# Half-precision gate matmuls ahead of the first transposes in a fused GNN, linear-attention and mixture-of-experts layer

## Chip, cores and metric

The kernel runs on one core of a Trainium2 chip. The time is device microseconds of one launch, and lower is better. A core has TensorE (PE, and PEld for its weight loads), VectorE (DVE), ScalarE (ACT), GpSimd (POOL) and SyncE (SP), which issues most of the DMAs.

## The reference

For 1250 rows of 1024 numbers: a layer norm, then a graph attention layer and a linear attention added to the input, then a mixture of experts on the result. The change touches the last part only, the choice of two of eight experts and what each row's output is weighted with:

```python
logits = xn @ Wg + bg
vals, idx = jax.lax.top_k(logits, K)                    # K = 2 of E = 8
topk_w = jax.nn.softmax(vals, axis=-1)
...
a = xf @ W1a_e + b1a_e
b = xf @ W1b_e + b1b_e
y = jax.nn.silu(a) * b @ W2_e + b2_e
return (acc + w_e[:, None] * y, None)
```

## The kernel before

All tiles have 128 partitions. The large matrix products are made of half-precision parts: each operand is split in a high and a low half, and `split_mm` (L287) issues three matmuls of 512 columns for the four products (L291, L292, L294). Engines are programmed apart and wait for each other's semaphores; each works its own list in the order in which it is written. Nothing reorders it.

The last stage works in *slots*. After routing, the 2500 pairs of row and expert are sorted by expert into at most 27 slots of 128 rows, each slot for one expert; here 23 are used. Three things are made by one-hot matrices. `oh_row` (128x128 for each of 20 pairs of choice and row tile, half precision, DVE L1696) says at which row of its slot a token stands. `oh_tile` (128x28, L1689 and L1693) says in which slot, times the token's number; 20 matmuls of `oh_row` and `oh_tile` (L1194) give the list of tokens of each slot, which VectorE turns to integers in `slot_sb` and `slot_out` (L1699, L1700). `oh_gate` (128x28, single precision, L1709 and L1713) says in which slot, times the softmax weight `wts`; 20 matmuls of it with `oh_row_f`, a single-precision copy of `oh_row` made by GpSimd (L649), give `gate`, the weight of each row of each slot (L1247). A single-precision matmul is recorded as two passes.

For each slot GpSimd gathers the rows from DRAM by an indirect DMA (`gather`, L634), TensorE turns them (`turn_g`, 8 transposes, L1210), ScalarE and VectorE evict a high and a low half (`xgt_high` L868, `xgt_low` L1726), `up` multiplies by the expert's first two matrices into banks 2 and 3 of PSUM, VectorE and ScalarE make `hid` (L1752, L886, L1756), `turn_hid` (L1218) and `down` follow, and VectorE adds bias, weights by `gate` and adds to the rows read back from the output (`y_out`, L1738 and L1741). Weights of the next expert arrive by SyncE's DMAs (`load_expert`, L450 to L453) in the buffers `est`, and are split by ScalarE (L340) and VectorE (L346) into `ew`.

Around the change each engine's order is:

- DVE: one-hots, `slot_sb`, `slot_out`, the softmax weights (L1703 to L1706), `oh_gate`, `xgt_low(0)`, copy of `gate` (L1766), the low halves of the last four weight chunks of expert 0 (L346).
- PE: the 20 list matmuls, `turn_g(0)`, the gate matmuls (L1247), then expert 0's `up(0)`.
- POOL: wait for both lists, load of the number of used slots to a register (L626), gathers 0 and 1, the copy `oh_row_f` (L649), gather 2, which waits for `turn_g(0)`.
- SP: the last two chunks of expert 0 (L491), which wait for DVE's L346 on the chunks whose buffers they take; biases of expert 0 (L437 to L439); expert 1, whose chunk 4 also waits for the gates, since `oh_row_f` and `oh_gate` lie in its buffers.

A helper, `link`, makes each small DVE operation signal and the next one wait for it:

```python
def link(ins):
    state["n"] += 1
    assert state["n"] <= per
    ins.then_inc(s, 1)
    dve.wait_ge(s, state["r"] * per + state["n"])
```

Of the kernel before, what the change touches and what calls it, by code (L numbers as in the profile page):

```python
# [38 lines left out]
BIG = 1024.0  # L39

# [5 lines left out]
def build(nc, x, src_t, dst_t, dst_rows, W, a, wqkv, wproj, bproj, ln_w, Wg, bg, W1a, b1a, W1b, b1b, W2, b2, out):  # L46
# [25 lines left out]
    with ExitStack() as ctx:  # L72
        def sb(name, shape, dt):
            return ctx.enter_context(nc.sbuf_tensor(name, shape, dt))

        def sem(name):
            return ctx.enter_context(nc.semaphore(name))
# [64 lines left out]
        gate = sb("gate", [P, SLOTS + 1], F32)  # L142

# [12 lines left out]
        def at(name, kb, shape, dt):  # L156
            return nc.alloc_sbuf_tensor_at(name, shape, dt, offset=base + int(kb * KB))
# [56 lines left out]
        oh_row_f = at("oh_row_f", 52, [P, TOPK * NT, P], F32)  # L214
        oh_gate = at("oh_gate", 62, [P, TOPK * NT, SLOTS + 1], F32)
# [43 lines left out]
        acc_ld = sem("acc_ld"); rowf_ready = sem("rowf_ready"); ohg_ready = sem("ohg_ready"); gate_mm = sem("gate_mm")  # L259
# [246 lines left out]
        def _(pool):  # L506
# [115 lines left out]
            pool.wait_ge(slots_ready, 2)  # L622
# [3 lines left out]
            used = pool.value_load(toti[0:1, 2, NE - 1:NE], min_val=NE, max_val=SLOTS)  # L626
# [21 lines left out]
            pool.wait_ge(place_ready, TOPK * NT)  # L648
            pool.tensor_copy(oh_row_f[:, :, :], oh_row[:, :, :]).then_inc(rowf_ready, 1)  # L649
# [281 lines left out]
        def _(pe):  # L931
# [311 lines left out]
            turn_g(0)  # L1243
            pe.wait_ge(rowf_ready, 1)
            pe.wait_ge(ohg_ready, 1)
            for q in range(TOPK * NT):
                mm = pe.matmul(ps[:, 6, 0:SLOTS + 1], oh_row_f[:, q, :], oh_gate[:, q, :], start=(q == 0), stop=(q == TOPK * NT - 1),  # L1247
                               skip_group_check=True)
            mm.then_inc(gate_mm, 1)

# [34 lines left out]
        def _(dve):  # L1285
# [375 lines left out]
            start, link = chain(dve_r, 30)  # L1661
# [25 lines left out]
            tiles_k = oh_tile[:, :, :].rearrange("p (k t) s -> p k t s", k=TOPK)  # L1687
            for k in range(TOPK):
                ins = dve.tensor_tensor(tiles_k[:, k, :, :], iota_s[:, :].unsqueeze(1).to_broadcast([P, NT, SLOTS + 1]),  # L1689
                                        tile_f[:, k, :].to_broadcast([P, NT, SLOTS + 1]), ALU.is_equal)  # L1690
            link(ins)
            for k in range(TOPK):
                ins = dve.tensor_tensor(tiles_k[:, k, :, :], tiles_k[:, k, :, :], tok[:, :].to_broadcast([P, NT, SLOTS + 1]), ALU.mult)  # L1693
# [13 lines left out]
            gates_k = oh_gate[:, :, :].rearrange("p (k t) s -> p k t s", k=TOPK)  # L1707
            for k in range(TOPK):
                ins = dve.tensor_tensor(gates_k[:, k, :, :], iota_s[:, :].unsqueeze(1).to_broadcast([P, NT, SLOTS + 1]),  # L1709
                                        tile_f[:, k, :].to_broadcast([P, NT, SLOTS + 1]), ALU.is_equal)  # L1710
            link(ins)
            for k in range(TOPK):
                ins = dve.tensor_tensor(gates_k[:, k, :, :], gates_k[:, k, :, :], wts[:, k, :].to_broadcast([P, NT, SLOTS + 1]), ALU.mult)  # L1713
# [9 lines left out]
            def xgt_low(s):  # L1723
                for b in range(2):
                    dve.wait_ge(xgt_hi, 2 * s + b + 1)
                    dve.scalar_tensor_tensor(xgt[1][:, 4 * b:4 * b + 4, :], ps[:, b, :].rearrange("p (k n) -> p k n", k=4), F_UP,  # L1726
                                             xgt[0][:, 4 * b:4 * b + 4, :], ALU.mult, ALU.subtract).then_inc(xgt_done, 1)
# [35 lines left out]

            xgt_low(0)
            dve.wait_ge(gate_mm, 1)
            link(dve.tensor_copy(gate[:, :], ps[:, 6, 0:SLOTS + 1]))  # L1766
# [74 lines left out]
```

## Time and profile before

| | us |
|---|---|
| median of 3 runs | 1260.53 |
| lowest and highest run | 1255.82, 1260.95 |
| the profiled execution | 1261.12 |
| its span | 1259.6 |
| TensorE busy | 1193.1 |
| VectorE busy | 789.6 |
| ScalarE busy | 379.0 |
| GpSimd busy | 204.1 |

All rows below are of the one profiled execution, with times from the start of its span. A busy time is the length of the instructions, an "idle before" the time that the engine stood still ahead of one, with the releaser that ended it behind an arrow. Matmuls overlap, so TensorE's speed is read from the distance between the starts of two instructions and not from the length of one.

### The profile page before, as it was taken

Reading aid. Unit: us, or ns where it says so; the run is one execution under the profiler, and the core shown is the slowest. Engines: PE = TensorE matmul, PEld = TensorE weight load, DVE = VectorE, ACT = ScalarE, POOL = GpSimd, SP = SyncE. Lnnn points to the kernel's source line nnn. Section 1 sums busy time; section 2 is a strip of 40 time slices with the busy share of each in tenths; the row PEclk is TensorE's granted clock in tenths of the full one; section 3 lists DMA queues with packets and bytes.
Section 4 is the critical chain, followed back from the end, with each engine's and each line's share of the span. In section 5 each row is a group of like instructions: output and inputs, shape, how many; then the busy total and the mean of one; then the engine's idle time right before and its main releaser. Section 6 shows DMA issues by size and latency. Waiting matters only on the chain.

```text
span 1259.6 us, 19624 instructions
## 1 busy us (share of the span) xinstructions
PE 1193.1 (95%) x6503; PEld 627.0 (50%) x6504; DVE 789.6 (63%) x1351; ACT 379.0 (30%) x553; POOL 204.1 (16%) x180
## 2 busy tenths in 40 slices
PE   6999999999998999999999999678999999999994
PEld 3444565566654544444444555454444444444552
DVE  6874676637753599948786454546764756647532
ACT  5522232213222122313353222216242442414310
POOL 3400000001000243310000000011332222323310
PEclk9999999999998999999999999759999999999998
DMA  7311121212121234314344454239956748566221
GB/s 245 121 30 54 45 66 58 66 33 74 49 70 31 75 114 142 126 70 110 83 123 134 167 166 151 97 102 381 326 197 240 244 165 287 208 223 206 84 96 51
DMA packets 85451, 167.20 MB, mean 133 GB/s; under 512 B 31354, under 2 KB 32170, under 8 KB 85392
## 3 DMA queue, kind: packets, MB, share of 16 engines
q1 hardware_dynamic: 49648, 113.19, 26.9%
q0 software_dynamic: 13984, 48.00, 11.3%
q10 hardware_dynamic: 21760, 5.25, 2.2%
q8 instruction: 34, 0.56, 0.2%
q14 instruction: 25, 0.20, 0.1%
HBM read 128.76 MB, written 34.22 MB: 129 GB/s over the span
## 4 chain that ended last, share of the span: by engine, by line
PE 76%; DMA 8%; DVE 7%; issue 4%; ACT 2%; POOL 1%; ACTq 1%; DVEq 0%; POOLq 0%
PE ps L291 23%; PE ps L292 22%; PE ps L294 22%; DMA xg<-xf_scratch,slot_sb 5%; PE ps L1002 3%; DMA acc<-out,slot_sb 2%; PE ps L1167 1%; PE ps L1210 1%; DVE acc L1741 1%; POOL xg L634 1%; DVE y_sb L1738 1%; PE ps L1157 1%; PE ps L1055 1%; PE ps L1247 1%; DVE ew L346 1%
## 5 line engine op out<-in xcount | busy, mean ns | idle before, releaser
L291 PE MATMUL ps<-w,xt 128*128 128x512 f16 x480 | 183.3, 382 | 1.9 <-DVE q_s L1588 1.9
L292 PE MATMUL ps<-w,xt 128*128 128x512 f16 x480 | 182.9, 381 | 0.0
L294 PE MATMUL ps<-w,xt 128*128 128x512 f16 x480 | 182.9, 381 | 0.0
L291 PE MATMUL ps<-ew,xgt 128*128 128x512 f16 x368 | 140.7, 382 | 0.0
L292 PE MATMUL ps<-ew,xgt 128*128 128x512 f16 x368 | 140.7, 382 | 0.0
L294 PE MATMUL ps<-ew,xgt 128*128 128x512 f16 x368 | 109.9, 380 | 0.0
L634 POOL DMA_INDIRECT xg<-xf_scratch,slot_sb x23 | 56.4, 2453 | 312.0 <-issue 283.9
L886 ACT ACTIVATE ga<-ga 128x512 f32<-128x512 f32 x23 | 14.5, 630 | 218.8 <-DVE ga L1752 218.8
L294 PEld LDWEIGHTS ps<-w,xt 128*128 (+1 forms) x480 | 47.2, 98 | 57.5 <-issue 1.6
L291 PE MATMUL ps<-h,adj 128*128 128x512 f16 x200 | 75.3, 377 | 0.2
L292 PE MATMUL ps<-h,adj 128*128 128x512 f16 x200 | 75.5, 378 | 0.0
L291 PEld LDWEIGHTS ps<-w,xt 128*128 (+1 forms) x480 | 47.3, 98 | 54.5 <-issue 4.5
L291 PE MATMUL ps<-ew,hidt 128*128 128x512 f16 x184 | 70.4, 383 | 3.1 <-DVE hidt L1731 3.1
L1752 DVE SCALAR_TENSOR_TENSOR ga<-ps,eb 128x512 f32<-128x512 f32 x23 | 15.8, 689 | 91.5 <-PE ps L294 91.5
L292 PEld LDWEIGHTS ps<-w,xt 128*128 (+1 forms) x480 | 47.3, 99 | 51.4 <-issue 1.1
L578 POOL DMA_DIRECT2D cnt_scratch<-cnt_sb x27 | 20.9, 773 | 308.9 <-ACT cnt_sb L733 308.9
L292 PE MATMUL ps<-ew,hidt 128*128 128x512 f16 x184 | 70.5, 383 | 0.0
L346 DVE SCALAR_TENSOR_TENSOR ew<-est,lnw_up,ew 128x1024 f16<-128x1024 f32 x56 | 68.6, 1277 | 0.1
L643 POOL DMA_INDIRECT out<-acc,slot_out x23 | 26.8, 1166 | 248.0 <-DVE acc L1741 236.0
L291 PE MATMUL ps<-xt,w 128*128 128x512 f16 (+1 forms) x192 | 65.8, 342 | 0.1
L292 PE MATMUL ps<-xt,w 128*128 128x512 f16 (+1 forms) x192 | 61.5, 342 | 0.0
L292 PE MATMUL ps<-m,qt 128*128 128x512 f16 x160 | 60.6, 379 | 0.0
(272 smaller groups left out, 2263.5 us busy)
## 6 DMA issues: line engine op xcount, KB each, us to landing
est<-in_W1a SPq DMA_DIRECT2D x64, 256.0 KB, 6.5
est<-in_W1b SPq DMA_DIRECT2D x64, 256.0 KB, 7.7
est<-in_W SPq DMA_DIRECT2D x32, 512.0 KB
stage<-in_wqkv SPq DMA_DIRECT2D x48, 256.0 KB, 2.8
cnt<-cnt_scratch POOLq DMA_DIRECT2D x10, 640.0 KB, 5.3
cnt_scratch<-cnt_sb POOLq DMA_DIRECT2D x26, 240.0 KB, 2.7
x_in<-in_x SPq DMA_DIRECT2D x10, 512.0 KB, 4.4
x<-in_x SPq DMA_DIRECT2D x10, 512.0 KB, 3.3
```

Of the source, the lines that this page charges most:

```text
L291: pe.matmul(o, lhs[0], rhs[n][0], start=first, stop=False, skip_group_check=True)
L292: pe.matmul(o, lhs[0], rhs[n][1], start=False, stop=False, skip_group_check=True)
L294: mm = pe.matmul(o, lhs[1], rhs[n][0], start=False, stop=last, skip_group_check=True)
L346: dve.scalar_tensor_tensor(ew[slot][1][:, c, :], est[s][:, :], lnw_up[:, c:c + 1] if c < KD else W_UP, ew[slot][0][:, c, :], ALU.mult, ALU ...
L578: pool.dma_start(cnt_block(PACK * b, n), cnt_sb[b % 2][:, 0:n, :]).then_inc(cnt_st[b % 2], 16)
L634: pool.indirect_dma_start(out=(xg_second if s == 1 else xg)[:, :], out_offset=None, in_=xf_dram, in_offset=rows_at(s)).then_inc(xg_second_ ...
L643: pool.indirect_dma_start(out=out, out_offset=bass.IndirectOffsetOnAxis(ap=slot_out[:, s:s + 1], axis=0), in_=acc[:, :], in_offset=None, b ...
L886: act.activation(ga[:, :], ga[:, :], ACT.Silu).then_inc(silu_done, 1)
L1002: mm = pe.matmul(ps[:, 7, j * COLS:(j + 1) * COLS], lhs_w[r][:, q, :], rhs_w[r][:, q, :], start=(j == 0 and q == 0), stop=(q == GROUP - 1) ...
L1055: mm = pe.transpose(ps[:, 6, k * P:(k + 1) * P], k_exp[c % 2][:, (4 * b + k) * P:(4 * b + k + 1) * P], ident[:, :])
L1157: mm = pe.transpose(ps[:, 4 + b, k * P:(k + 1) * P], xfm[u][:, (4 * b + k) * P:(4 * b + k + 1) * P], ident[:, :])
L1752: dve.scalar_tensor_tensor(g[:, :], ps[:, 2 + b, :], 1.0 / (F_UP * W_UP), eb[slot][:, b * F:(b + 1) * F], ALU.mult, ALU.add).then_inc(ab_d ...
```

## The change

- `oh_row_f` and GpSimd's copy that made it are gone. The gate matmuls take `oh_row` in half precision.
- The weight is multiplied by 2^15 and split in three half-precision parts, each rest being multiplied by 2^11 (five dependent operations on 128x20 in place of none). `oh_gate` holds three one-hot matrices times the three parts, 84 columns, in half precision; six products on VectorE in place of a comparison for each choice and a product for each choice.
- The one-hot by slot is kept unmultiplied in `oh_one` and serves `oh_tile` and `oh_gate`.
- The gate matmuls stand ahead of `turn_g(0)` in TensorE's list. Four small operations on VectorE add the three sums to `gate`, ahead of `xgt_low(0)`; before, one copy stood behind it.
- GpSimd waits for `slot_sb` alone and issues gathers 0 and 1 at once; the wait for `slot_out` and the register load come behind them.
- The new tiles lie elsewhere; SyncE's waits are as before.

```diff
-        oh_row_f = at("oh_row_f", 52, [P, TOPK * NT, P], F32)
-        oh_gate = at("oh_gate", 62, [P, TOPK * NT, SLOTS + 1], F32)
+        oh_one = at("oh_one", 127.25, [P, TOPK * NT, SLOTS + 1], F16)
+        oh_gate = at("oh_gate", 128.5, [P, TOPK * NT, PARTS, SLOTS + 1], F16)
...
-            pool.wait_ge(slots_ready, 2)
             for u in range(2):
                 pool.wait_ge(xf_st[u], 16 * (NT // 2 + 1))
                 pool.wait_ge(x2_st[u], 16 * (NT // 2 + 1))
-            used = pool.value_load(toti[0:1, 2, NE - 1:NE], min_val=NE, max_val=SLOTS)
+            pool.wait_ge(slots_ready, 1)
...
             gather(0)
             gather(1)
-            pool.wait_ge(place_ready, TOPK * NT)
-            pool.tensor_copy(oh_row_f[:, :, :], oh_row[:, :, :]).then_inc(rowf_ready, 1)
+            pool.wait_ge(slots_ready, 2)
+            used = pool.value_load(toti[0:1, 2, NE - 1:NE], min_val=NE, max_val=SLOTS)
             gather(2)
...
-            turn_g(0)
-            pe.wait_ge(rowf_ready, 1)
             pe.wait_ge(ohg_ready, 1)
             for q in range(TOPK * NT):
-                mm = pe.matmul(ps[:, 6, 0:SLOTS + 1], oh_row_f[:, q, :], oh_gate[:, q, :], start=(q == 0), stop=(q == TOPK * NT - 1),
-                               skip_group_check=True)
+                mm = pe.matmul(ps[:, 6, 0:PARTS * (SLOTS + 1)], oh_row[:, q, :], oh_gate[:, q, :, :].rearrange("p a s -> p (a s)"), start=(q == 0),
+                               stop=(q == TOPK * NT - 1), skip_group_check=True)
             mm.then_inc(gate_mm, 1)
+            turn_g(0)
...
-            gates_k = oh_gate[:, :, :].rearrange("p (k t) s -> p k t s", k=TOPK)
-            for k in range(TOPK):
-                ins = dve.tensor_tensor(gates_k[:, k, :, :], iota_s[:, :].unsqueeze(1).to_broadcast([P, NT, SLOTS + 1]),
-                                        tile_f[:, k, :].to_broadcast([P, NT, SLOTS + 1]), ALU.is_equal)
-            link(ins)
-            for k in range(TOPK):
-                ins = dve.tensor_tensor(gates_k[:, k, :, :], gates_k[:, k, :, :], wts[:, k, :].to_broadcast([P, NT, SLOTS + 1]), ALU.mult)
+            link(dve.tensor_scalar(wpart[:, :, :, 0], wts[:, :, :], S_UP, None, ALU.mult))
+            link(dve.scalar_tensor_tensor(wrest[:, 0, :, :], wts[:, :, :], S_UP, wpart[:, :, :, 0], ALU.mult, ALU.subtract))
+            link(dve.tensor_scalar(wpart[:, :, :, 1], wrest[:, 0, :, :], P_UP, None, ALU.mult))
+            link(dve.scalar_tensor_tensor(wrest[:, 1, :, :], wrest[:, 0, :, :], P_UP, wpart[:, :, :, 1], ALU.mult, ALU.subtract))
+            link(dve.tensor_scalar(wpart[:, :, :, 2], wrest[:, 1, :, :], P_UP, None, ALU.mult))
+            for q in range(PARTS):
+                for k in range(TOPK):
+                    ins = dve.tensor_tensor(oh_gate[:, NT * k:NT * k + NT, q, :], ones_k[:, k, :, :],
+                                            wpart[:, k, :, q].to_broadcast([P, NT, SLOTS + 1]), ALU.mult)
             ins.then_inc(ohg_ready, 1)
...
+            dve.wait_ge(gate_mm, 1)
+            sums = [ps[:, 6, q * (SLOTS + 1):(q + 1) * (SLOTS + 1)] for q in range(PARTS)]
+            link(dve.tensor_scalar(gate_sum[:, 0, :], sums[2], 1.0 / P_UP, None, ALU.mult))
+            link(dve.tensor_tensor(gate_sum[:, 1, :], gate_sum[:, 0, :], sums[1], ALU.add))
+            link(dve.scalar_tensor_tensor(gate_sum[:, 0, :], gate_sum[:, 1, :], 1.0 / P_UP, sums[0], ALU.mult, ALU.add))
+            link(dve.tensor_scalar(gate[:, :], gate_sum[:, 0, :], 1.0 / S_UP, None, ALU.mult))
             xgt_low(0)
-            dve.wait_ge(gate_mm, 1)
-            link(dve.tensor_copy(gate[:, :], ps[:, 6, 0:SLOTS + 1]))
```

TensorE's list behind the list matmuls, before:

```order
L1194 MATMUL ps<-oh_tile,oh_row 128x28 [waits place_ready] x20
L1210 MATMUL ps<-ident,xg 128x128 [waits xg_ld]
L1210 MATMUL ps<-ident,xg 128x128 x7
L1247 MATMUL ps<-oh_gate,oh_row_f 128x28 [waits ohg_ready,rowf_ready]
L1247 MATMUL ps<-oh_gate,oh_row_f 128x28 x19
L1252 TENSOR_LOAD toti
```

and of the change:

```order
L1198 MATMUL ps<-oh_tile,oh_row 128x28 [waits place_ready] x20
L1249 MATMUL ps<-oh_gate,oh_row 128x84 [waits ohg_ready]
L1249 MATMUL ps<-oh_gate,oh_row 128x84 x19
L1214 MATMUL ps<-ident,xg 128x128 [waits xg_ld]
L1214 MATMUL ps<-ident,xg 128x128 x7
L1255 TENSOR_LOAD toti
```

The gate matmuls now stand ahead of the transposes of the gathered rows, and wait for VectorE alone.

VectorE's list from the weights to the first slot's low half, before:

```order
L1706 TENSOR_SCALAR wts<-wts,valid 128x2 [waits dve_r]
L1709 TENSOR_TENSOR oh_gate<-iota_s,tile_f 128x280 [waits dve_r]
L1709 TENSOR_TENSOR oh_gate<-iota_s,tile_f 128x280
L1713 TENSOR_TENSOR oh_gate<-oh_gate,wts 128x280 [waits dve_r]
L1713 TENSOR_TENSOR oh_gate<-oh_gate,wts 128x280
L1726 SCALAR_TENSOR_TENSOR xgt_146<-ps,xgt_145 128x512 [waits x2_st1,xf_st1,xf_st0,xgt_hi,x2_st0,pos_ready]
```

and of the change:

```order
L1711 TENSOR_SCALAR wpart<-wts 128x20 [waits dve_r]
L1712 SCALAR_TENSOR_TENSOR wrest<-wts,wpart 128x20 [waits dve_r]
L1713 TENSOR_SCALAR wpart<-wrest 128x20 [waits dve_r]
L1714 SCALAR_TENSOR_TENSOR wrest<-wrest,wpart 128x20 [waits dve_r]
L1715 TENSOR_SCALAR wpart<-wrest 128x20 [waits dve_r]
L1718 TENSOR_TENSOR oh_gate<-oh_one,wpart 128x10x28 [waits dve_r]
L1718 TENSOR_TENSOR oh_gate<-oh_one,wpart 128x10x28 x5
L1772 TENSOR_SCALAR gate_sum<-ps 128x28 [waits x2_st1,xf_st1,xf_st0,gate_mm,x2_st0,pos_ready]
L1773 TENSOR_TENSOR gate_sum<-gate_sum,ps 128x28 [waits dve_r]
L1774 SCALAR_TENSOR_TENSOR gate_sum<-gate_sum,ps 128x28 [waits dve_r]
L1775 TENSOR_SCALAR gate<-gate_sum 128x28 [waits dve_r]
L1732 SCALAR_TENSOR_TENSOR xgt_146<-ps,xgt_145 128x512 [waits xgt_hi,dve_r]
```

The split of the weight stands ahead of the products, and the evictions of the first slot now stand behind the gates.

## Rows read from the trace of the kernel before

**Rows 1.** The page, parts 1 and 4: busy times, and the last chain by engine.
```profile
PE 1193.1 (95%) x6503; PEld 627.0 (50%) x6504; DVE 789.6 (63%) x1351; ACT 379.0 (30%) x553; POOL 204.1 (16%) x180
...
PE 76%; DMA 8%; DVE 7%; issue 4%; ACT 2%; POOL 1%; ACTq 1%; DVEq 0%; POOLq 0%
```

**Rows 2.** Waits of PE, 800 to 1260: us in total, times, longest.
```profile
PE ps L1210 <- DMA xg<-xf_scratch,slot_sb: 10.2, 7, 6.2
```

**Rows 3.** The chain of waits, 810 to 900: start us, us, what.
```profile
826.55 4.42 DMA xg<-xf_scratch,slot_sb
831.02 1.97 PE ps L1210 x8
832.99 8.37 PE ps L1247 x40
```

**Rows 4.** Timeline of PE, 812 to 882: start, us, instruction.
```profile
841.17 0.61 PE L291 MATMUL ps<-ew,xgt 128*128 128x512 f16 x1
841.57 0.63 PE L292 MATMUL ps<-ew,xgt 128*128 128x512 f16 x1
842.00 0.63 PE L291 MATMUL ps<-ew,xgt 128*128 128x512 f16 x1
...
853.18 1.04 PE L1210 MATMUL ps<-ident,xg_second 128*128 128x128 f32 x8
...
859.87 0.63 PE L291 MATMUL ps<-ew,xgt 128*128 128x512 f16 x1
```

**Rows 5.** Timeline of DVE, 812 to 882.
```profile
818.89 0.18 DVE L1682 TENSOR_SCALAR tile_i<-pos 128x20 int32<-128x20 int32 x1
819.11 0.18 DVE L1683 CAST tile_f<-tile_i 128x20 f32<-128x20 int32 x1
...
824.86 0.19 DVE L1699 TENSOR_SCALAR slot_sb<-ps 128x28 int32<-128x28 f32 x1 [0.30 <-PE ps L1194]
...
825.97 0.81 DVE L1709 TENSOR_TENSOR oh_gate<-iota_s,tile_f 128x280 f32<-128x280 f32 x2
...
832.98 1.36 DVE L1726 SCALAR_TENSOR_TENSOR xgt<-ps,xgt 128x512 f16<-128x512 f32 x2 [5.36 <-ACT xgt L868]
...
841.61 2.36 DVE L346 SCALAR_TENSOR_TENSOR ew<-est,ew 128x1024 f16<-128x1024 f32 x2
```

**Rows 6.** Groups by line and shape, DVE, 812 to 830: busy us, mean ns.
```profile
L1709 DVE TENSOR_TENSOR oh_gate<-iota_s,tile_f 128x280 f32<-128x280 f32 x2 | 0.8, 446 | 0.0
L1693 DVE TENSOR_TENSOR oh_tile<-oh_tile,tok 128x280 f16<-128x280 f16 x2 | 0.8, 446 | 0.0
```

**Rows 7.** Weight loads by line (min/median/max ns), then the timeline of PE from 147.
```profile
L1194 PEld LDWEIGHTS ps<-oh_tile,oh_row x20: 102/104/106, 821.5 to 824.6; 128*128 128x128 f16 x20
...
L1002 PEld LDWEIGHTS ps<-rhs_w,lhs_w x480: 97/98/98, 147.2 to 375.2; 128*128 128x128 f16 x160
...
147.27 0.58 PE L1002 MATMUL ps<-rhs_w,lhs_w 128*128 128x160 f16 x6
147.69 0.38 PE L291 MATMUL ps<-xt,w 128*128 128x512 f16 x1
```

**Rows 8.** Timeline of POOL: the third gather, and one of a change of expert.
```profile
833.26 0.95 POOL L634 DMA_INDIRECT xg<-xf_scratch,slot_sb  x1 [1.97 <-PE ps L1210]
...
881.71 5.37 POOL L634 DMA_INDIRECT xg<-xf_scratch,slot_sb  x1 [0.30 <-issue]
```

**Rows 9.** Timeline of ACT: conversions of the first two of the last chunks.
```profile
833.52 1.99 ACT L340 ACTIVATE ew<-est 128x1024 f16<-128x1024 f32 x2
```

**Rows 10.** SP's queue, and the DMA view of 842 to 846: KB, us to landing.
```profile
845.39 0.43 SPq L439 DMA_DIRECT2D eb<-in_b  x1
...
eb<-in_b SPq DMA_DIRECT2D x1, 512.0 KB, 7.9
```

**Rows 11.** Stretches: us, PE, PEld, DVE, ACT, POOL busy, granted clock, DMA share, GB/s.
```profile
844.00:845.00 1.00, 1.00 (x5) 0.36 (x4) 0.00 (x0) 0.00 (x0) 0.00 (x0) 0.73 0.92 303
...
861.00:862.00 1.00, 1.00 (x4) 0.36 (x3) 1.00 (x2) 1.00 (x2) 0.69 (x2) 0.70 1.07 393
```

More of the change, by code:

```diff
@@ L39 @@
 BIG = 1024.0
+PARTS = 3
+S_UP, P_UP = 2.0 ** 15, 2.0 ** 11
 def ds(start, size):
@@ L142, in build @@
         gate = sb("gate", [P, SLOTS + 1], F32)
+        gate_sum = sb("gate_sum", [P, 2, SLOTS + 1], F32)
+        wpart = sb("wpart", [P, TOPK, NT, PARTS], F16)
+        wrest = sb("wrest", [P, 2, TOPK, NT], F32)
         base = (nc.sbuf_base + 63) // 64 * 64
@@ L258, in build @@
         hid_mm = sem("hid_mm"); hidt_hi = sem("hidt_hi"); hidt_done = sem("hidt_done"); g2_done = sem("g2_done"); y_ready = sem("y_ready"); sum_ready = sem("sum_ready"); sum_st = sem("sum_st")
-        acc_ld = sem("acc_ld"); rowf_ready = sem("rowf_ready"); ohg_ready = sem("ohg_ready"); gate_mm = sem("gate_mm")
+        acc_ld = sem("acc_ld"); ohg_ready = sem("ohg_ready"); gate_mm = sem("gate_mm")
         halves = [W[:, 0:HALF], W[:, HALF:D]]
@@ L1658, in _ @@
             dve.sem_inc(mask_ready, 1)
-            start, link = chain(dve_r, 30)
+            start, link = chain(dve_r, 40)
             start(0)
@@ L1687, in _ @@
             tiles_k = oh_tile[:, :, :].rearrange("p (k t) s -> p k t s", k=TOPK)
+            ones_k = oh_one[:, :, :].rearrange("p (k t) s -> p k t s", k=TOPK)
             for k in range(TOPK):
-                ins = dve.tensor_tensor(tiles_k[:, k, :, :], iota_s[:, :].unsqueeze(1).to_broadcast([P, NT, SLOTS + 1]),
+                ins = dve.tensor_tensor(ones_k[:, k, :, :], iota_s[:, :].unsqueeze(1).to_broadcast([P, NT, SLOTS + 1]),
                                         tile_f[:, k, :].to_broadcast([P, NT, SLOTS + 1]), ALU.is_equal)
@@ L1692, in _ @@
             for k in range(TOPK):
-                ins = dve.tensor_tensor(tiles_k[:, k, :, :], tiles_k[:, k, :, :], tok[:, :].to_broadcast([P, NT, SLOTS + 1]), ALU.mult)
+                ins = dve.tensor_tensor(tiles_k[:, k, :, :], ones_k[:, k, :, :], tok[:, :].to_broadcast([P, NT, SLOTS + 1]), ALU.mult)
             for k in range(TOPK):
```

## The prediction

> **What bounds the kernel now.** I read the page first. TensorE is busy for 95% of the span and makes 76% of the chain that ended last [rows 1], so a saving counts only where TensorE waits, or works on something that can be shortened. Next I asked who waited for whom from 800 us on [rows 2]: TensorE waits 10.2 us in seven places for gathered rows, 6.2 of it at once. The expert stage behind it is a chain in which each engine waits for another's work, and nothing in it waits for a fixed time. What is won ahead of its first large matmul should therefore reach the end.
>
> The chain of waits around that place [rows 3] is short: GpSimd loads a register and starts the first gather at 826.55, the rows land 4.47 us later, eight transposes run for 1.97 us, and the 40 passes of the gate matmuls hold TensorE for 8.4 us. Only then, at 841.17, does the first large matmul start [rows 4], although VectorE had the slot's second half ready at 832.98 + 1.36 = 834.34 [rows 5]. So some 6.8 us of the path are gate matmuls alone, and TensorE waits 6.2 us ahead of the transposes, with nothing to do.
>
> **The change, part by part.**
> *VectorE ahead of the gates.* The pair that compares into `oh_gate` goes, as the one-hot made earlier is used again. Five dependent operations on 128x20 and six products of 128x280 come in place of two products. A dependent small one costs the spacing of its like, 819.11 - 818.89 = 0.22 [rows 5]: 5 x 0.215 = 1.07 us. Two of 128x280 take 0.81 us and one lasts 0.446 [rows 5, 6], so the next starts after 0.364: six take 5 x 0.364 + 0.446 = 2.27 us. They start where the comparison stood, at 825.97, and end at 825.97 + 1.07 + 2.27 = 829.31. TensorE waits for that, but stood idle to 831.02. The products are new in having half precision on both sides. Were each at half the rate they would end near 828.2; at a full 0.81 us for each pair and a wait between pairs, at 829.6.
>
> *The gate matmuls.* No row shows 84 half-precision columns at the low clock that holds here. Bounds: from the large matmuls at this clock, 842.00 - 841.57 = 0.43 us for 512 columns [rows 4], so 84 columns are 0.070 us and twenty are 1.4 us, if the weight load hides. The other end is load and matmul one after the other: a load lasts 0.104 us here [rows 7], so 20 x 0.174 = 3.5 us. The nearest row is the six of 160 columns: 147.69 - 147.27 = 0.42 us, 0.070 each at the full clock, while each load is shown as 0.098 [rows 7]. There the load is hidden, under 160 columns' time. I take 1.4 us. They run from 829.31 + 0.06 = 829.37 to 830.77.
> The Trainium skill, "TensorE: Matmul & The Clock Gate", section "The mechanism", says that a weight load overlaps with a running matmul only when their row groups differ. All of these use the whole array, so by it the sum would take the 3.5 us; the six of 160 columns speak against it.
>
> *GpSimd.* The register load and its wait move behind the first two gathers, and the 2.33 us copy to single precision goes. The list of rows is ready at 824.86 + 0.19 = 825.05 [rows 5]; the gather started 1.5 us later [rows 3]. Woken by another engine, GpSimd starts in some 0.3 us (832.99 [rows 3] to 833.26 [rows 8]). So the gather can start near 825.35, and the rows land near 829.8; if nothing is won, at 830.9. The gate matmuls end at 830.77, so this part costs or gives nothing in the likeliest case: its cover is 1 us of gate work.
>
> *Transposes and what follows.* The transposes start at 830.77, not 831.02. From their start to the end of VectorE's second half it was 834.34 - 831.02 = 3.32 us, and with 0.06 for the hand-over the first large matmul starts at 830.77 + 3.32 + 0.06 = 834.15. TensorE's own register load ahead of it has the 1.4 us between the transposes' end and that start as its cover. VectorE now waits for the gates and adds four small operations ahead of its two halves: about 831.0 + 4 x 0.21 = 831.9, while its first half can't start before 832.7, so 0.8 us is left to hide them. The copy of 0.19 us behind the halves goes.
> *Sum:* 841.17 - 834.15 = **7.0 us**.
>
> *What starts earlier with it.* The third gather waits for the transposes and moves with them by 0.3 us. ScalarE's two conversions (833.52, 1.99 us [rows 9]) are done one by one at 834.3 and 835.3, so VectorE's conversions start at 834.3 instead of 841.61. SyncE's loads of the last two chunks, the biases and the second expert's weights wait for those conversions, so they move by 7.2 us, slightly more than TensorE. The last bias is issued at 845.39 and needs 7.9 us [rows 10]: it lands at 853.3, while TensorE goes over from the first slot's matmuls to the next transposes at 853.18 [rows 4], so there is no slack. That distance stays, but the third gather now shares the queues with those loads: 0 to 1 us lost, taken as 0. SyncE's wait for the gates ahead of chunk 4 moves from 841.36 [rows 3] to 831.0 and stays hidden behind the waits for conversions.
>
> *TensorE's clock.* After 841.17 it stays at half speed until 844.5 [rows 11]: half of 3.4 us, 1.7 us, is lost. The full clock came only after 3.4 us of large matmuls, though the gate passes had kept the engine busy. Now 1.4 us of idling stands ahead of the same matmuls. In the second slot the large matmuls began at 859.87 [rows 4] and the clock rose at 861.6 [rows 11], 1.7 us later; that would give 0.8 us, and twice the stretch of before would cost 1.7 us. I take no change.
>
> The profiled execution took 1261.1 us, so its like comes to 1254.1. The median of the runs shown is 0.6 us below it: 1260.5 - 7.0 = **1253.5 us**. About 0.5% (6.3 us) is what a measurement of this kernel can tell from no change; the three runs lie 5.1 us apart. The forecast is just beyond it.
>
> **The rivals.**
> 1. *Loads don't hide* under 84 columns: 2.1 us more, a gain of 4.9, 1255.6 us. For it: the load as shown is longer than 0.070 us. Against: the 160-column matmuls. Chance 0.10. What the page's rule says is this case.
> 2. *The front is shorter:* the products run at a faster rate, and then the gathered rows, at 829.8, release the transposes. Gain 831.02 - 829.8 + 6.8 = 8.0, 1252.5 us. For it: both operands are now 16 bit. Against: one is a broadcast, and the comparable 16-bit output of before took the same 0.446 us as the single-precision one [rows 6]. Chance 0.12.
> 3. *Part is given back at once:* the clock rises later, or the biases land behind the first slot's matmuls. Up to 1.7 us: gain 5.3, 1255.2 us. For it: the idle 1.4 us, and biases without slack. Chance 0.18.
> 4. *Nothing is gained:* the weights bind the second slot, which then waits out the 7 us, and the time is 1260 us. Against: those loads hang on the conversions, which move too. Chance 0.03.
> 5. *Slower:* the moved gathers and weight conversions meet worse in the expert stage. A gather's issue is drawn out to 5.37 us where conversions run beside it [rows 8], against 0.95; TensorE waited 4.0 us in six later places [rows 2]. If each of the seven changes of expert met half of that 4.4 us more, some 2.0 us, it would be 14 us: 1267.5 us. It decides from 7.0 us of new waits, and is over 0.5% from 13.3. Against: all of it hangs on TensorE's progress and moves with it. Chance 0.02.
>
> **How the numbers follow.** My case has 0.55, and the predicted time is its 1253.5 us. The range takes in cases 1 to 3 and the bounds of the clock and the front: 8.0 + 0.8 us of gain and the runs' own spread below (1250.0), and 4.9 less some loss at the clock above (1257.0). Faster by over 0.5%: about 0.44 of my case's 0.55 (the rest falls below 6.3 us), case 2, and 0.02 of case 3: 0.58. Within 0.5%: 0.40. Slower: 0.02.
>
> **What would show it.** In the profile after, `oh_gate`'s last product ends near 829.3, counted from the same start; the twenty gate matmuls take 1.4 us, not 3.5; TensorE then starts the transposes without waiting for the gather; the first gather starts 1.0 to 1.2 us earlier; the first large matmul is 7.0 us earlier, and the span shorter by as much. It is wrong if the spacing of the gate matmuls is over 0.1 us, if the first slot's output waits for biases, if the half-speed stretch is much over 3.4 us, or if the waits for gathered rows behind it grow beyond 4.0 us.

## The result and the profile after

| | before | after |
|---|---|---|
| median of 12 runs each, side by side | 1257.03 us | 1250.21 us |
| lowest and highest | 1253.43 and 1263.03 | 1247.30 and 1253.56 |
| profiled execution | 1261.12 us | 1253.56 us |
| its span | 1259.6 us | 1251.8 us |

The ratio is 0.9938, with a 95% interval of 0.9919 to 0.9957: 7.8 us less of 1257.0, between 5.4 and 10.2. The medians themselves lie 6.8 us apart. The time came out 3.3 us below the forecast, just inside its range (1250.0 to 1257.0). The three runs of before that the forecast started from are among the twelve; their median, 1260.5 us, is 3.5 us above that of all.

The page after. Part 1, and the shares of the chain that ended last (part 4), to be set against [rows 1]:

```profile
PE 1187.6 (95%) x6483; PEld 619.7 (50%) x6484; DVE 791.5 (63%) x1361; ACT 379.0 (30%) x553; POOL 201.7 (16%) x179
...
PE 79%; DMA 7%; DVE 7%; issue 3%; ACT 2%; POOL 1%; DVEq 0%; ACTq 0%; POOLq 0%
```

These tell little: TensorE is as busy as before. The change shows in the timeline of TensorE from 812 to 850 us, to be set against [rows 4]:

```profile
820.47 3.29 PE L1198 MATMUL ps<-oh_tile,oh_row 128*128 128x28 f16 x20 [6.18 <-DVE oh_row L1700]
...
828.33 1.58 PE L1249 MATMUL ps<-oh_gate,oh_row 128*128 128x84 f16 x20 [4.57 <-DVE oh_gate L1718]
829.71 1.95 PE L1214 MATMUL ps<-ident,xg 128*128 128x128 f32 x8
833.16 0.58 PE L296 MATMUL ps<-ew,xgt 128*128 128x512 f16 x1 [1.50 <-DVE xgt L1732]
...
845.65 1.04 PE L1214 MATMUL ps<-ident,xg_second 128*128 128x128 f32 x8
...
849.48 0.65 PE L1222 MATMUL ps<-ident,hid 128*128 128x128 f32 x4 [2.79 <-DVE hid L1762]
```

The gate matmuls now wait for VectorE, not for a DMA. The transposes follow them without a wait. The only stop behind them is 1.50 us for the high and low halves of the first slot's rows (`xgt`), of which VectorE makes the last, and the first large matmul starts at 833.16.

VectorE around the same place, to be set against [rows 5], and the first gather's issue on GpSimd:

```profile
823.80 0.19 DVE L1703 TENSOR_SCALAR slot_sb<-ps 128x28 int32<-128x28 f32 x1 [0.30 <-PE ps L1198]
...
824.91 0.20 DVE L1711 TENSOR_SCALAR wpart<-wts 128x20 f16<-128x20 f32 x1
...
826.02 2.25 DVE L1718 TENSOR_TENSOR oh_gate<-oh_one,wpart 128x280 f16<-128x280 f16 x6
830.05 0.19 DVE L1772 TENSOR_SCALAR gate_sum<-ps 128x28 f32<-128x28 f32 x1 [1.78 <-PE ps L1249]
...
830.70 0.18 DVE L1775 TENSOR_SCALAR gate<-gate_sum 128x28 f32<-128x28 f32 x1
831.62 1.40 DVE L1732 SCALAR_TENSOR_TENSOR xgt<-ps,xgt 128x512 f16<-128x512 f32 x2 [0.74 <-ACT xgt L872]
833.27 2.36 DVE L351 SCALAR_TENSOR_TENSOR ew<-est,ew 128x1024 f16<-128x1024 f32 x2 [0.25 <-ACT ew L345]
```

```profile
824.89 1.04 POOL L638 DMA_INDIRECT xg<-xf_scratch,slot_sb  x1 [276.64 <-DVE slot_out L1704]
```

The four operations on `gate_sum` end at 830.88, and VectorE then still waits 0.74 us for ScalarE: they are hidden.

**Where the time went.** Two executions of one program can stand some microseconds apart ahead of the place that is looked at, so I count from the start of the twenty list matmuls (`oh_tile`), ahead of which the change does nothing. Each number is the difference of two starts in the timeline of TensorE; "first slot" is from the first large matmul to the second slot's transposes, "to hid" from there to the transposes of `hid`.

| from the list matmuls to | before | after | forecast |
|---|---|---|---|
| gate matmuls | +11.25 | +7.86 | +7.84 |
| transposes | +9.49 | +9.24 | +9.24 |
| first large matmul | +19.64 | +12.69 | +12.62 |
| then: first slot | 12.01 | 12.49 | 12.01 |
| to hid | 3.83 | 3.83 | 3.83 |
| list matmuls themselves start at | 821.53 | 820.47 | |
| first large matmul to the end of the span | 418.43 | 418.64 | |

Up to the first large matmul it is 6.95 us shorter, forecast 7.02. The two spans differ by 7.8: 6.95, and 1.06 us that lies ahead of the list matmuls, less 0.21 behind. So up to the first large matmul the change did what was worked out. What was off is the time that it was taken from.

### The profile page after: what moved, and what is told of

Read it like the earlier page. It is cut to its first block, busy times and chain, and to the rows that moved or that the text cites. A ratio compares the mean times of both kernels' runs of the same rounds, so it can differ in the third digit from the quotient of the medians.

```text
span 1251.8 us, 19592 instructions
## 1 busy us (share of the span) xinstructions
PE 1187.6 (95%) x6483; PEld 619.7 (50%) x6484; DVE 791.5 (63%) x1361; ACT 379.0 (30%) x553; POOL 201.7 (16%) x179
## 3 DMA queue, kind: packets, MB, share of 16 engines
q0 software_dynamic: 13984, 48.00, 11.3%
## 4 chain that ended last, share of the span: by engine, by line
PE 79%; DMA 7%; DVE 7%; issue 3%; ACT 2%; POOL 1%; DVEq 0%; ACTq 0%; POOLq 0%
PE ps L296 24%; PE ps L297 23%; PE ps L299 23%; DMA xg<-xf_scratch,slot_sb 5%; PE ps L1006 3%; DMA acc<-out,slot_sb 1%; PE ps L1171 1%; PE ps L1214 1%; POOL xg L638 1%; DVE acc L1747 1%; DVE y_sb L1744 1%; PE ps L1161 1%; PE ps L1059 1%; DVE ew L351 1%; DVE stats L1310 1%
```

## The experiments

All of them compute the whole result. Beside each timed one stand the runs of before in the same series. The table has the landmarks of every profile, counted in the same way:

```
                      list at   gates   transp.  1st large  first slot  to hid   1st large to end   span
before                 821.53  +11.25   + 9.49    +19.64      12.01      3.83        418.43        1259.6
e5_before_again        817.42  +11.16   + 9.40    +19.55      12.94      3.83        416.43        1253.4
e7_single_first        817.87  + 9.83   +18.38    +21.83      12.85      3.83        424.10        1263.8
after                  820.47  + 7.86   + 9.24    +12.69      12.49      3.83        418.64        1251.8
e1_half_only           815.10  +11.26   + 9.50    +12.97      10.46      5.61        418.93        1247.0
e2_transposes_first    817.45  +10.54   + 8.78    +12.25      11.05      5.35        419.30        1249.0
e3_gates_twice         816.87  + 7.86   +10.63    +14.08      11.71      3.93        415.35        1246.3
e4_warm_all            817.25  + 7.85   + 8.81    +11.72      10.36      4.98        415.83        1244.8
e6_biases_early        817.32  +10.49   + 8.73    +12.20      10.36      3.82        415.78        1245.3
e8_warm_biases         816.14  + 9.80   + 8.86    +11.81      10.35      3.82        416.15        1244.1
e9_biases_early_timed  816.63  +10.55   + 8.79    +12.27      10.35      3.83        414.10        1243.0
```

**e1_half_only: the precision alone.** The gates stay in three half-precision parts, but the order on TensorE and the gathers' start are those of before.

```diff
@@ on top of the change, GpSimd
-            pool.wait_ge(slots_ready, 1)
+            pool.wait_ge(slots_ready, 2)
+            used = pool.value_load(toti[0:1, 2, NE - 1:NE], min_val=NE, max_val=SLOTS)
...
             gather(1)
-            pool.wait_ge(slots_ready, 2)
-            used = pool.value_load(toti[0:1, 2, NE - 1:NE], min_val=NE, max_val=SLOTS)
@@ TensorE
+            turn_g(0)
             pe.wait_ge(ohg_ready, 1)
             for q in range(TOPK * NT):
...
             mm.then_inc(gate_mm, 1)
-            turn_g(0)
@@ VectorE
+            xgt_low(0)
             dve.wait_ge(gate_mm, 1)
...
             link(dve.tensor_scalar(gate[:, :], gate_sum[:, 0, :], 1.0 / S_UP, None, ALU.mult))
-            xgt_low(0)
```

> The changed kernel with both changes of order undone: the transposes of the first slot stand ahead of the half-precision gate matmuls again, the gates' eviction behind the first slot's low halves, and the register load ahead of the gathers. Counted from the start of the 20 list matmuls, the first large matmul began after 19.64 us in the kernel before and after 12.69 us in the changed one. Theory (the precision alone shortens the path): the transposes start at 9.5 us as before, the gates' 1.4 us lie in the pause in which the first slot is evicted, and the first large matmul starts at 9.49 + 3.39 = 12.9 us, so all but 0.2 us of the gain is there and the time is that of the changed kernel within what can be measured. Rival (the order does half of the work): the gates still stand between the transposes and the large matmuls and cost their 1.4 us and a hand-over, 14.3 us or more.

Measured: 1249.87 us (6 runs, 1248.84 to 1251.64) beside 1257.59 (11 runs, 1253.80 to 1262.91); ratio 0.9938, interval 0.9920 to 0.9956. TensorE's timeline, and below it the row of VectorE on which the first slot's output depends:

```profile
824.60 1.97 PE L1213 MATMUL ps<-ident,xg 128*128 128x128 f32 x8 [6.21 <-DMA xg<-xf_scratch,slot_sb]
826.36 1.61 PE L1249 MATMUL ps<-oh_gate,oh_row 128*128 128x84 f16 x20
828.07 0.48 PE L296 MATMUL ps<-ew,xgt 128*128 128x512 f16 x1
```

```profile
840.59 0.69 DVE L1757 SCALAR_TENSOR_TENSOR ga<-ps,eb 128x512 f32<-128x512 f32 x1 [2.74 <-DMA eb<-in_b]
```

The first large matmul is at +12.97, against +12.69 with the whole change. All but 0.3 us of the 6.95 comes from the precision: the gate matmuls, now 1.6 us, lie in the pause in which TensorE would wait for VectorE's halves, and it stops for nothing. GpSimd's copy to single precision is gone here too, but it was not on the path of before: there it ended at 831.29, and the passes began at 832.78, right behind the transposes. Its row in the profile of before:

```profile
828.96 2.33 POOL L649 CAST oh_row_f<-oh_row 128x2560 f32<-128x2560 f16 x1
```

The row of `ga` above shows what comes up once the path is shorter: the first slot took 10.46 us in place of 12.49, since the clock was full within a microsecond, and the transposes of `hid` came 1.8 us later behind it (5.61 against 3.83), because VectorE waited for a bias.

**e2_transposes_first: e1 with the gathers at once.**

```diff
@@ on top of e1_half_only
-            pool.wait_ge(slots_ready, 2)
-            used = pool.value_load(toti[0:1, 2, NE - 1:NE], min_val=NE, max_val=SLOTS)
+            pool.wait_ge(slots_ready, 1)
...
             gather(1)
+            pool.wait_ge(slots_ready, 2)
+            used = pool.value_load(toti[0:1, 2, NE - 1:NE], min_val=NE, max_val=SLOTS)
```

> The changed kernel with one change of order undone: transposes ahead of the gate matmuls, eviction of the gates behind the first low halves; the gathers are still issued at once. Theory: the gathered rows are there at about 8.8 us from the start of the list matmuls (issue at 4.42, 4.4 us to land), the transposes start then instead of at 9.24, the gates hide in the pause behind them, and the first large matmul starts at 12.2 us, 0.45 us earlier than in the changed kernel. Rival: gates between the transposes and the large matmuls cost their 1.4 us, and it starts at 13.6 us or later.

Measured: 1250.70 us, one run. The transposes:

```profile
826.23 1.97 PE L1214 MATMUL ps<-ident,xg 128*128 128x128 f32 x8 [5.49 <-DMA xg<-xf_scratch,slot_sb]
```

They start at +8.78 against +9.50 with the register load ahead of the gather: the early gather is worth 0.72 us where it is on the path. The first large matmul is at +12.25, 0.44 us earlier than with the gates ahead of the transposes. So the change's order is not the shorter one: the gates end 0.5 us after the rows have landed, and then 1.5 us stand empty that they would have filled.

**e3_gates_twice: do they lie on the path, and what does one cost?**

```diff
-            for q in range(TOPK * NT):
+            for q in [*range(TOPK * NT)] * 2:
```

> The changed kernel with the 20 gate matmuls issued twice; the second set overwrites the first, so the result is the same. Theory (in the changed kernel the gate matmuls stand on the path and a weight load hides under 84 columns): 40 matmuls take 2.8 us instead of 1.4, the transposes start 1.4 us later, and the first large matmul at 12.69 + 1.4 = 14.1 us from the start of the list matmuls. Rival (the gathered rows are late and release the transposes): less than 0.7 us later. Rival (the loads were only hidden by a queue that had filled while TensorE waited): the second twenty take more than 1.4 us, up to 3.5.

Measured: 1248.03 us, one run. From the timeline:

```profile
824.73 2.98 PE L1249 MATMUL ps<-oh_gate,oh_row 128*128 128x84 f16 x40 [4.56 <-DVE oh_gate L1718]
827.50 1.95 PE L1214 MATMUL ps<-ident,xg 128*128 128x128 f32 x8
```

The transposes moved by 10.63 - 9.24 = 1.39 us for twenty more, 0.069 us each, and the first large matmul by the same 1.39, to +14.08. The loads hide for the second twenty as well, so it is no effect of a queue that had filled during the wait, and the gates are on the path with their full length. The one time, which is lower than that of the changed kernel though the path is 1.4 us longer, says that a single run can't show such a difference here.

**e5_before_again: the kernel before, unchanged.** There is no edit.

> The kernel before, unchanged, profiled once more. In the profile of before the rank matmuls started at 815.0 us; in the profiles of the changed kernel and of three experiments, whose code ahead of that point is the same, at 814.0, 808.6, 811.0 and 810.4. Theory (that profile, and the three runs first shown, lay high by chance, by what the granted clock does behind TensorE's waits): the rank matmuls start anywhere between 808 and 816, and from the start of the list matmuls to the first large matmul it is 19.6 us again within 0.3, since that stretch is at half speed throughout. Rival (the kernel before is slower ahead of the change for a reason of its own, as by where its tiles lie): 815 us again, within 0.5.

Measured: 1254.88 us, one run; the other runs of before in the series had 1255.91 as median (11 runs, 1252.53 to 1262.41). Its timeline:

```profile
810.93 0.25 PE L1187 MATMUL ps<-mask,tri 128*128 128x80 bf16 x1 [2.05 <-DVEq L1658]
...
817.42 3.29 PE L1194 MATMUL ps<-oh_tile,oh_row 128*128 128x28 f16 x20 [6.17 <-DVE oh_row L1696]
826.82 1.97 PE L1210 MATMUL ps<-ident,xg 128*128 128x128 f32 x8 [6.10 <-DMA xg<-xf_scratch,slot_sb]
828.58 8.57 PE L1247 MATMUL ps<-oh_gate,oh_row_f 128*128 128x28 f32 x40
836.97 0.61 PE L291 MATMUL ps<-ew,xgt 128*128 128x512 f16 x1
```

The same code reached the list matmuls 4.1 us earlier than in the profile of before, took +19.55 over the stretch that is changed (against +19.64), and had a span 6.2 us shorter. The stretch up to the first large matmul repeats to 0.1 us; what surrounds it doesn't. The clearest piece lies where TensorE has waited 2.94 us for `al_rep` at 390 us. The transposes behind that wait and the two stretches there, first in the profile of before, then in this run of the same kernel (columns of the stretches: its length, busy time and count of PE, PEld, DVE, ACT and POOL, granted clock, DMA share, GB/s):

```profile
391.40 4.64 PE L1027 MATMUL ps<-ident,al_rep 128*128 128x128 f32 x20 [2.94 <-DVE al_rep L1537]
...
392.00:396.00 4.00, 4.00 (x20) 3.92 (x20) 0.00 (x0) 0.00 (x0) 0.00 (x0) 0.50 0.00 0
396.00:400.00 4.00, 4.00 (x17) 1.63 (x15) 0.69 (x1) 1.87 (x4) 0.00 (x0) 0.83 0.00 0
```

```profile
389.82 2.50 PE L1027 MATMUL ps<-ident,al_rep 128*128 128x128 f32 x20 [2.93 <-DVE al_rep L1537]
...
392.00:396.00 4.00, 4.00 (x21) 1.90 (x21) 0.69 (x1) 1.88 (x4) 0.00 (x0) 1.00 0.00 0
396.00:400.00 4.00, 4.00 (x20) 1.82 (x19) 1.84 (x2) 0.60 (x1) 0.00 (x0) 1.00 0.00 0
```

After the same wait the clock went to half in one execution and not in the other. At 0.50 from 391.4 to 396 and 0.83 for 4 us more, some 0.5 x 4.6 + 0.17 x 4 = 3.0 us are lost. The same transposes took 4.64 us in the profiles of before and after, 3.37 and 3.62 in two others, and 2.50 in the remaining seven. The first two slots vary in the same way. In e5 the clock stayed at half for 5.2 us behind the first large matmul, where it was 3.4 us in the profile of before [rows 11], so that the first slot took 12.94 us and not 12.01; and in its second slot the clock stayed full, where in the profile of before it fell. In e5:

```profile
842.00:843.00 1.00, 1.00 (x5) 0.45 (x4) 0.00 (x0) 0.97 (x1) 0.00 (x0) 0.89 0.65 254
...
854.00:858.00 4.00, 3.53 (x23) 2.10 (x22) 3.88 (x5) 4.00 (x5) 1.78 (x1) 1.00 1.05 390
```

In the profile of before:

```profile
858.00:862.00 4.00, 3.88 (x14) 2.50 (x15) 3.88 (x5) 4.00 (x5) 1.35 (x2) 0.57 1.05 389
```

Over the eleven profiles, whatever the kernel, the list matmuls began between 815.10 and 821.53; the profile of before is the latest of all.

**e7_single_first: the new order with the old gates.** The kernel before, with its 40 single-precision passes ahead of the transposes.

```diff
@@ on top of the kernel before
-            turn_g(0)
             pe.wait_ge(rowf_ready, 1)
             pe.wait_ge(ohg_ready, 1)
...
             mm.then_inc(gate_mm, 1)
+            turn_g(0)
```

> The kernel before with the order of the change alone: its single-precision gate matmuls ahead of the first slot's transposes, nothing else. Theory (the gain is the precision's; the order has none of its own): the gate matmuls wait for GpSimd's copy of the one-hots, which ends at 9.8 us from the start of the list matmuls, take 8.6 us, the transposes follow at 18.4 and the first large matmul at 21.8 us, 2.1 us later than in the kernel before. Rival (any order in which the gates stand ahead of the transposes is good): the first large matmul starts before 19.6 us.

Measured: 1265.32 us, one run.

```profile
827.70 8.74 PE L1246 MATMUL ps<-oh_gate,oh_row_f 128*128 128x28 f32 x40 [6.53 <-POOL oh_row_f L649]
836.25 1.95 PE L1210 MATMUL ps<-ident,xg 128*128 128x128 f32 x8
839.70 0.58 PE L291 MATMUL ps<-ew,xgt 128*128 128x512 f16 x1 [1.50 <-DVE xgt L1726]
```

The order alone makes the path 2.2 us longer (+21.83): the passes wait 6.5 us for GpSimd's copy to single precision, and the pause for VectorE's halves comes on top. The rest of the 1265.32 us is not this price: behind the first large matmul the run took 424.10 us, against 418.43 and 416.43 in the two profiles of before. In this stretch TensorE waited 7.1 us for gathered rows in seven places, against 4.0 and 2.5 in six. Whether the later third gather causes that, or a single run happens to have it, is not tested.

**e4_warm_all: the clock.** The changed kernel, with extra half-precision matmuls into an unused bank wherever TensorE waits in this stretch; nobody reads what they make.

```diff
+            def warm(n, cols=HALF):
+                for _ in range(n):
+                    pe.matmul(ps[:, 4, 0:cols], ew[0][0][:, 0, 0:P], ew[0][0][:, 1, 0:cols], start=True, stop=True, skip_group_check=True)
+            pe.wait_ge(ew_done, KD + 4)
+            warm(14)
...
+                warm(1, 128)
                 pe.wait_ge(place_ready, q + 1)
...
             mm.then_inc(place_mm, 1)
+            warm(16)
...
             turn_g(0)
+            warm(5)
...
                     turn_g(1)
+                    warm(12)
```

> The changed kernel with extra matmuls, whose output nobody reads, in TensorE's idle times: 14 of 512 columns behind the rank matmuls, one of 128 columns ahead of each of the 20 list matmuls, 16 of 512 behind them, 5 behind the first slot's transposes and 12 behind the second slot's. Theory (what is left of the half-speed clock here is due to idle times ahead of it): the granted clock is full by the gates, which then take 0.7 to 1.0 us, the transposes 1.0 us instead of 1.95, the stretch of 4.4 us of large matmuls at half speed goes (2.2 us), and the 3.3 us in the second slot too (1.6 us): about 5 us less in the span, a time of 1245. Rival (the clock does not follow such work, or the extra matmuls stand in the way): no gain, or a loss of up to 4 us where they run at half speed and overrun the pauses.

Measured: 1245.80 us (6 runs, 1244.72 to 1247.08) beside 1257.59 (11 runs); ratio 0.9901, interval 0.9884 to 0.9919.

```profile
825.10 0.94 PE L1257 MATMUL ps<-oh_gate,oh_row 128*128 128x84 f16 x20 [1.11 <-DVE oh_gate L1728]
826.06 1.09 PE L1222 MATMUL ps<-ident,xg 128*128 128x128 f32 x8
...
828.97 0.38 PE L296 MATMUL ps<-ew,xgt 128*128 128x512 f16 x1 [0.74 <-DVE xgt L1742]
```

The gates take 0.94 us (loads still hidden: 0.039 us from one matmul's start to the next) and the transposes 1.09. These start at +8.81, as early as in e2: it is the gathered rows that hold them now. The first large matmul is at +11.72, and the first slot takes 10.36 us in place of 12.49. That is 3.1 us up to the second slot's transposes, of which the biases take 1.15 back (`ga` waited 2.57 us for `eb`). One part of the expectation failed: in the second slot the clock was at half again for 3.4 us, from 846.3 to 849.8, in spite of the twelve extra matmuls.

```profile
847.00:848.00 1.00, 1.00 (x3) 0.30 (x2) 1.00 (x2) 1.00 (x2) 1.00 (x1) 0.50 1.05 391
```

In e5, e6 and e9 it stayed full there without any. So e4 shows what the extra matmuls do up to the end of the first slot, and no run shows what keeps the clock full behind it.

**e6_biases_early, and e9_biases_early_timed (the same kernel, timed).** e2 with the first expert's biases loaded two chunks earlier on SyncE.

```diff
@@ on top of e2_transposes_first, SyncE
             for c in range(KD, NC):
+                if c == KD + 2:
+                    for u in range(2):
+                        sp.wait_ge(x2_st[u], 16 * (NT // 2 + 1))
+                        sp.wait_ge(xf_st[u], 16 * (NT // 2 + 1))
+                    sp.wait_ge(lg_ready, NT)
+                    load_biases(0, 0)
                 sp.wait_ge(ew_done, c + 3)
...
-            for u in range(2):
-                sp.wait_ge(x2_st[u], 16 * (NT // 2 + 1))
-                sp.wait_ge(xf_st[u], 16 * (NT // 2 + 1))
-            sp.wait_ge(lg_ready, NT)
-            load_biases(0, 0)
```

> The experiment with the transposes first, and SyncE's three loads of the first expert's biases issued ahead of the last two weight chunks, as soon as the routing of the last row tile is done, instead of behind them. Theory (the third rival's second half: where the clock rises early, the first slot's output waits for its biases): in the two experiments with the transposes first, 5.6 and 5.35 us passed from the second slot's transposes to those of hid, and 3.83 us where the large matmuls ran longer at half speed; with the biases there it is 3.8 us whatever the clock does, 1.5 to 1.8 us less. Rival (the gathered rows or ScalarE's table load bind there): it stays above 5 us where the first slot's matmuls take less than 11.5 us.

> The kernel with the transposes first and the first expert's biases loaded early, timed against the kernel before; it has no extra matmuls. Its one profile lay at 1247.1 us with the clock rising early in the first slot. Theory (first large matmul 0.4 us earlier than in the changed kernel; the wait for biases of up to 1.8 us gone where the clock rises early; the first slots otherwise as in the changed kernel): about 1 us under the changed kernel, 1249 us, which these rounds can't tell from 1250. Rival (the early biases take 3 us or more off in the middle): 1247 us or less, and the extra matmuls of the two other experiments were worth little.

Measured: 1247.07 us in one run of e6; e9 1247.05 us (6 runs, 1244.77 to 1251.11) beside 1255.93 (11 runs), ratio 0.9933, interval 0.9909 to 0.9958. In e6 the same operation of VectorE, and the clock over the first large matmuls, which begin at 829.52, with the last gates ahead of them:

```profile
840.15 0.69 DVE L1759 SCALAR_TENSOR_TENSOR ga<-ps,eb 128x512 f32<-128x512 f32 x1 [0.60 <-PE ps L299]
```

```profile
828.00:829.50 1.50, 1.41 (x21) 1.23 (x19) 1.42 (x3) 1.44 (x3) 0.94 (x1) 0.58 0.00 0
829.50:830.50 1.00, 0.98 (x5) 0.51 (x6) 0.86 (x5) 1.00 (x2) 0.00 (x0) 1.00 0.56 106
```

The wait for the bias is gone, "to hid" is 3.82 again, and the first slot takes 10.36. From the list matmuls to `hid` the kernel takes 12.20 + 10.36 + 3.82 = 26.4 us, the changed one 29.0. In the timed runs these 2.6 us can't be told from nothing: the ratios are 0.9933 and 0.9938, each uncertain by 0.002. The 1247.05 us lie on the line of the rival (1247 or less) and not at the 1249 expected, but runs that spread over 6 us don't decide between them.

**e8_warm_biases: both together.** e6 with e4's extra matmuls (15, 128 columns, 20, 2 and 12), and 11 more ahead of the wait for `al_rep`.

```diff
@@ on top of e6_biases_early and e4's additions
+                for _ in range(11):
+                    pe.matmul(ps[:, 0, :], xt[0][:, 0, 0:P], xt[0][:, 1, 0:HALF], start=True, stop=True, skip_group_check=True)
                 pe.wait_ge(alrep_ready, 1)
```

> The kernel with transposes first and early biases, with extra matmuls in TensorE's waits as in the earlier experiment (15 of 512 columns behind the rank matmuls, one of 128 ahead of each list matmul, 20 behind them, 2 behind the gates, 12 behind the second slot's transposes), and 11 more ahead of the matmuls that turn the row of attention terms, near 390 us, where TensorE waits 2.9 us and the clock fell afterwards in some profiles. Theory: the first large matmul starts 11.3 us after the list matmuls began, the first slot takes 10.4 us, 3.8 us follow to the transposes of hid, so 1.5 us less than in the earlier experiment with extra matmuls; the clock stays full behind 390 us, which takes away up to 3 us in the runs that had it: 1242 to 1243 us in the median. Rival (the clock falls for another reason, or the extra matmuls cost): 1245 us or more.

Measured: 1244.82 us (6 runs, 1241.86 to 1247.33) beside 1255.91 (11 runs); ratio 0.9901, interval 0.9875 to 0.9926. Its timeline at 387 us, where before TensorE stood idle for 2.94 us, and the stretch behind it:

```profile
387.25 2.54 PE L1031 MATMUL ps<-xt 128*128 128x512 f16 x11
...
390.36 2.50 PE L1034 MATMUL ps<-ident,al_rep 128*128 128x128 f32 x20 [0.57 <-DVE al_rep L1553]
```

```profile
392.00:396.00 4.00, 4.00 (x24) 2.22 (x23) 0.69 (x1) 1.88 (x4) 0.00 (x0) 1.00 0.00 0
```

The clock stayed full behind 390 us, but in six other profiles it did so without the extra matmuls, so that this is their doing is not shown. The first large matmul is at +11.81, where +11.3 was expected: with everything at the full clock the transposes wait 1.26 us for the gathered rows (+8.86). The 1242 to 1243 us expected did not come. The time is 1 us below e4's, less than its interval; that the two changes add up is not shown. It is the lowest median of the versions tried, but no different from e4 by measurement.

## Why the prediction came out as it did

**The step that failed is the base of the last sum**, and not the 7.0 us taken from it: "The median of the runs shown is 0.6 us below it: 1260.5 - 7.0". I took three runs and one profile for the kernel's level. That they agreed with each other I read as support, but it was chance: three runs that lie 5.1 us apart fix a median only to a few microseconds. Over twelve runs it is 1257.03, so the base was 3.5 us too high, and with it the forecast. Set against the true base, my 1253.5 is a gain of 3.5 us, where 6.8 was measured between the medians and 7.8 by the ratio. 1257.03 - 7.0 = 1250.0 would have met the 1250.21; that it meets it to 0.2 us is in part luck too, since the gain itself is known only to lie between 5.4 and 10.2 us. e5 shows where such distance comes from: outside the stretch that is changed, 4.1 us ahead of it and 2.0 behind it, in the same code. The largest piece that I could place, 3.0 us, lies behind a wait of TensorE where the clock fell in one execution and not in the other; the first two slots are another. Why it falls in one and not in the other stays open.

**VectorE ahead of the gates: right.** The last product ended at 820.47 + 7.80 against 7.78 forecast; the five small operations took 1.11 us (1.07), the six products 2.25 (2.27).

**The gate matmuls: right.** Twenty start over 829.71 - 828.33 = 1.38 us, against 1.4; rival 1, loads that don't hide, would have been 3.5. e3 settles it at 0.069 us each.

The Trainium skill, "TensorE: Matmul & The Clock Gate", section "The mechanism", lists among what overlaps that a load does so with running matmuls only where the row groups differ. This case's traces do not agree: the loads of all twenty use the whole array (128*128 in the rows), and they are hidden. The same section says elsewhere that a load for a background weight buffer can also be pulled ahead of running matmuls; that would fit, but no run here shows which buffer a load goes to.

**GpSimd: the size wrong, the conclusion right.** The first gather started at +4.42 against +5.02 before, 0.6 us earlier and not 1.0 to 1.2. By its code GpSimd waits for `slot_sb`, which was ready at 823.80 + 0.19 = 823.99 (the row names `slot_out`, written next, as the releaser), and it needed 0.90 us from there to its issue. I had taken 0.3 from a hand-over by TensorE [rows 8]; why it is longer here, no run shows. Nothing hangs on it in the changed kernel: the rows take some 4.4 us to land, so they are there at 829.3, and the gates end at 829.7. e2 shows 0.72 us where it does matter.

**Transposes and what follows: right.** 833.16 - 829.71 = 3.45 us against 3.38, and VectorE's four additions end 0.74 us before its first half could start, forecast 0.8.

**Rival 2, a shorter front:** no. With both operands at 16 bit, one of them a broadcast, the six products took 2.25 us, 0.36 from one to the next, as long as in the single-precision pair before [rows 5].

**Rival 3, part given back:** not shown. The clock stayed at half for 4.4 us behind the first large matmul and not 3.4, and the first slot took 0.48 us more. But in e5, the kernel before once again, it was 5.2 us and a first slot of 12.94, longer than in the changed kernel; and in e3 and e7, which have the same idle 1.5 us ahead of the large matmuls, 2.7 and 5.1 us. So the difference of 0.48 us is within what one and the same kernel does, and my 3.4 us of one profile was one draw among several. This row of the profile after holds the change of clock:

```profile
837.00:838.00 1.00, 1.00 (x5) 0.44 (x4) 0.00 (x0) 0.00 (x0) 0.00 (x0) 0.74 0.90 356
```

The biases did not land late in it: "to hid" is 3.83 as before. But they had no slack, as the prediction said. In e1, e2 and e4, where the first slot is 1.4 to 2.1 us shorter, the hidden load comes up with 1.2 to 1.8 us, and e6 removes it.

**Rival 4, nothing gained:** the time behind the first large matmul is 418.64 us against 418.43, so nothing was waited out. **Rival 5, worse waits for gathers:** TensorE waits 2.8 us for rows in seven later places, against 4.0 in six before and 2.5 in e5, so this part varies by itself as much as it moved:

```profile
PE ps L1214 <- DMA xg<-xf_scratch,slot_sb: 2.8, 7, 0.7
```

**Which part did it.** The gain on the path is the precision's. Alone it gives 6.67 of the 6.95 us of the path (e1), the order alone costs 2.2 (e7), and with half precision the old order is the shorter by 0.44 (e2). The new order saves 0.25 us ahead of the transposes, and pays for it with gates that fill no pause. The timed runs agree as far as they reach: with the precision alone (e1) the ratio is 0.9938, as with the whole change.

## What to carry to other kernels

A sum over one stretch can be right to 0.1 us and the forecast still miss, if its base is one profile and three runs. Where the gain is of the size of the runs' spread, predict the difference, and give the base an uncertainty of its own. To check such a sum, compare distances between landmarks around the change, which here repeated to 0.1 us while the times of one kernel lay 10 us apart. And before short work is moved ahead of a step, look for a pause behind that step: in e1 and e2 the gate matmuls fitted there and cost nothing.

## What the runs showed that was not expected

- The runs of one and the same kernel lay between 1252.5 and 1263.0 us. The profiles of two of its executions differ in the granted clock after a short wait of TensorE: at 392 to 396 us 0.50 in one execution and 1.00 in another of the same code.
- Weight loads that are shown as longer than the matmuls' spacing cost nothing: twenty loads of 0.147 us each lie under matmuls that start every 0.069 us in the profile after, and in e4 at the full clock loads of 0.096 under a spacing of 0.039, near the half of it.
- How long the clock stayed at half behind the first large matmul differs from profile to profile: 3.4 and 5.2 us in two of the kernel before, with 40 single-precision passes of 28 columns directly ahead; 4.4, 2.7 and 5.1 us in after, e3 and e7, with an idle 1.5 us there. With the 20 half-precision gate matmuls there, and next to no pause, it was shorter in all four profiles: 1.4 us in e2, 0.3 in e1, and none in e6 and e9. That this is due to the gate matmuls is not tested.
- A faster clock uncovers a DMA: at the full clock the first slot ends 2.1 us sooner, and a load that had been hidden costs 1.2 us (e4).
